# First layer of a two-layer graph network: new distribution of groups and products over the turns, new order within the turns without products

## The chip, the cores and the metric

The kernel runs on one core of one Trainium2 chip. The metric is the device time of one execution in microseconds (us), the median of several runs. The core has five engines with instruction queues of their own: TensorE (PE, matrix products; PEld is its weight load), VectorE (DVE), ScalarE (ACT), GpSimd (POOL) and SyncE (SP). Each works through its queue in order; they are tied together by semaphores alone.

## The reference, cut to what matters

3125 nodes, 103125 edges sorted by destination, 128 features. Two residual layers: an attention layer over 8 heads of 16 features, and a layer that sums by relation (32 types, expressed in 8 bases).

```python
h = relu(layernorm(x))
# layer 1 (attention), per head
hw    = h @ W;  e = leaky_relu(a_src[src] + a_dst[dst])
alpha = softmax of e over the edges of one dst
x     = x + segment_sum(hw[src] * alpha, dst) + bias0
h = relu(layernorm(x))
# layer 2 (relations)
agg[r, n] = sum of h[src] * weight over edges of type r into n
x = x + relu(einsum("rnd,rdf->nf", agg, W_rel) + bias1 + h @ loop)
```

## The kernel before

After a short preparation the kernel writes a table of source rows (`table0`, one row a node) to DRAM, and then works through the edges of the first layer in two ways.

**The dense edges.** The first 256 tiles of 128 edges lie in two windows of 512 destinations. They are handled as 64 *groups* of four tiles. For a group Scalar builds two one-hot arrays (`low_one_hot`, and from group 37 on `high_one_hot`; before that Vector builds the second), TensorE multiplies them (`counted`), and Vector adds the result into a table of edge counts (`count`). When the first 37 groups are in, the first window is complete, and *products* can start: 400 of them, of which the first 189 belong to the first window. For a product Vector writes 128x512 elements into a ring of eight (L1173), TensorE multiplies them (L1652); at the end of 25 products of a head Scalar copies the sum (`dense_sums`, L800). Product 189 and those after it need all 64 groups.

**The sparse edges.** The other tiles are taken eight at a time in 69 *turns*, `t` = 0 to 68. Of each turn GpSimd gathers eight blocks of rows from `table0` by indirect DMA (L669, in a ring of four turns: the gathers of turn t+4 wait for the message of turn t). SyncE fetches the scores of the destinations (`destinations(t + 2)`, ten DMAs, L555 and L559). Scalar turns the destinations into a one-hot array (`one_hot_T(t + 2)`, L763 and L767), TensorE multiplies it with the scores (`scores0(t + 1)`, L1600), Vector makes the messages (`message0(t)`, L1127 and L1130), TensorE sums them into windows (`part_sums(t - 1)`, L1611), Scalar copies the sums (L771), TensorE doubles them (`sums0(t - 1)`, L1618 and L1619), and Vector adds them to the table of sums (`add0(t - 1)`, L1144).

**Blocks.** When a block of 128 destinations is complete, a turn in `START` closes it: TensorE fetches the sums (`block_sums`), Vector divides, adds to `x` and takes statistics (`output_b`), Scalar takes the root (`root_b`, L695); a turn later Vector makes the scales (`scales_b`, L986 and L988), Scalar normalises (`normalise_b`, L821), SyncE stores the row of the second layer's table (`store_b`, L547), TensorE turns and multiplies it (L1693, L1701, L1702) and Scalar copies both results (L827, L835).

`schedule()` fills the list `TURNS`: which groups and products each turn carries, by a budget of "room" for a turn. `DENSE_END` is the turn of the last product, 59 before and after. In the turns behind it Scalar also clears memory for the second layer (`clear`, L808). Every engine's program is one loop over `t` that reads `TURNS`; the order of a turn's steps on an engine is the order in which they are written in that loop. A turn's items are cut in three parts, and steps such as `sums0` stand between the parts.

The second layer begins with 706 gathers on GpSimd (L678), which wait until the second layer's table is stored (`s_tab1`) and the memory is clear.

Of the kernel before, what the change touches and what calls it, by code (L numbers as in the profile page):

```python
# [62 lines left out]
SECOND_WINDOW = INDEX[(H, 0)]  # L63
# [7 lines left out]
WINDOW_READY = 37  # L71
BLOCK_TILE, BLOCK_STEP = 48, 33
# [3 lines left out]
def schedule():  # L76

    todo = [("count", g) for g in range(WINDOW_READY)]
    late = [("count", g) for g in range(WINDOW_READY, CG)]
    for k in range(SECOND_WINDOW):  # L80
        todo.append(("product", k))
        if k % 6 == 5 and late:
            todo.append(late.pop(0))
    todo += late
    todo += [("product", k) for k in range(SECOND_WINDOW, NPROD)]
    turns, at, room = [], 0, 8.3
    for t in range(NS):
        room += 6.1
        turns.append([])
        while at < len(todo) and room > 0:  # L90
            kind, i = todo[at]
            room -= 0.7 if kind == "product" else 1.9 if i < WINDOW_READY else 0.8
            turns[t].append(todo[at])
            at += 1
    assert at == len(todo)
    return turns
# [54 lines left out]
def build(nc, x, src_t, dst_t, dst_r, src_r, typ_r, typ_t, wgt_t, w_att, att_src, att_dst, bias0, basis,  # L151
# [5 lines left out]
    with ctx:  # L157
# [534 lines left out]
        def _(act):  # L692
# [144 lines left out]
            with act.If(general < 1):  # L837
# [10 lines left out]
                for t in range(NS):  # L848
                    if t:
                        part_sums(t - 1)  # L850
                    if t + 2 < NS:
                        one_hot_T(t + 2)
                    if t - 1 in CLEARED:
                        clear(t - 1)
# [18 lines left out]
                    for g in counts_of(t + 1):  # L873
                        if g - LOS <= max(counts_of(t), default=-1):
                            low_one_hot(g)
                            ahead_of = g + 1
                        if g == high_of and g - 2 <= max(counts_of(t), default=-1):
                            high_one_hot(g)
                            high_of = g + 1
                    if t in START:  # L880
                        root_b(START.index(t))
# [86 lines left out]
        def _(dve):  # L968
# [277 lines left out]
            with dve.If(general < 1):  # L1246
# [37 lines left out]
                for t in range(NS):  # L1284
# [5 lines left out]
                    if t - 1 in START:  # L1290
                        scales_b(START.index(t - 1))
                    for n, part in enumerate(parts(t)):
# [15 lines left out]
                    if t and t < NS - 1:  # L1308
                        add0(t - 1)
# [236 lines left out]
        def _(pe):  # L1546
# [158 lines left out]
            with pe.If(general < 1):  # L1705
# [6 lines left out]
                for t in range(NS):  # L1712
# [5 lines left out]
                    if t in START and t > DENSE_END:  # L1718
                        block_sums(START.index(t))
                    if t + 1 < NS:  # L1720
                        scores0(t + 1)
                    if t in START and t <= DENSE_END:
# [140 lines left out]
```

How the kernel before makes its waits and increments, by code:

```python
        @block.sync  # L517
# [8 lines left out]
            sp.dma_start(dst_next[0:P - 1, :], dst_t[1:P, 0:XT]).then_inc(s_edges, 16)  # L526
            sp.dma_start(dst_next[P - 1:P, :], dst_t[0:1, 1:XT + 1]).then_inc(s_edges, 16)
            sp.dma_start(typ_i, typ_t).then_inc(s_edges, 16)
            sp.dma_start(wgt[:], wgt_t).then_inc(s_edges, 16)
            for q in range(4):
                sp.dma_start(comp4[32 * q:32 * q + R, :], w_comp).then_inc(s_const, 16)
            sp.dma_start(basis_sb[:], basis.rearrange("b d f -> d b f")).then_inc(s_const, 16)
            sp.dma_start(loop_sb[:], w_loop).then_inc(s_const, 16)
            sp.dma_start(bias0_b[:], bias0.partition_broadcast(P)).then_inc(s_const, 16)
            sp.dma_start(bias1_b[:], bias1.partition_broadcast(P)).then_inc(s_const, 16)
            sp.wait_ge(s_ea, 2)
            for c in range(NC):
                sp.wait_ge(s_row0, c + 1)
                sp.dma_start(table0[c * CW:c * CW + CW, :].rearrange("(b p) f -> p b f", p=P),
                             hw[:, c * CB:c * CB + CB, :]).then_inc(s_tab0, 16)
            sp.wait_ge(s_flag, 1)
            general = sp.value_load(flag[0:1, 0:1], min_val=0, max_val=1)
            def store_b(p, ordered):
                sp.wait_ge(s_hc, p + NC + 1)
                blk = slice(ORDER[p] * P, ORDER[p] * P + P)
                sp.dma_start(table1[blk, :], h1T[:, blk] if ordered else h1_b).then_inc(s_tab1, 16)
```

## Time and profile before

| what | us |
|---|---|
| median of 3 runs | 1724.76 (1720.45 to 1727.92) |
| the profiled execution | 1713.71 |
| its span in the profile | 1711.9 |
| DVE busy in the span | 1331.6 (78%) |
| PE busy | 1320.7 (77%) |
| POOL busy | 1204.9 (70%) |
| ACT busy | 686.2 (40%) |

An engine's busy share is a mean over stages: the preparation up to 69 us, the first layer to 813 us, and the second layer behind it. What a stage is limited by is read from the waits in that stage.

### The profile page before, as it was taken

The page shows a single profiled execution, that of the slowest core. Times are in us where ns is not written, and L with a number is a line of the kernel's source. Part 1 is how long each engine was busy: PE and PEld are TensorE (multiplying, and loading weights), DVE is VectorE, ACT ScalarE, POOL GpSimd, SP SyncE. Part 2 cuts the span into 40 slices and gives each one's busy share as a digit, 9 for nine tenths or more (in the row PEclk, how much of TensorE's full clock was granted, in tenths as well). Part 3 has the DMA queues.
Part 4 walks back from the last instruction along what each step waited for, and adds up shares of the span by engine and source line. Part 5 has one row for each costly group of instructions (what it writes and reads, how often), then busy time and mean ns, then how long its engine had stood idle before and what let it go on. Part 6 is the DMA issues. An engine that isn't in the chain of part 4 may idle for free.

```text
span 1711.9 us, 28114 instructions
## 1 busy us (share of the span) xinstructions
PE 1320.7 (77%) x8020; PEld 785.5 (46%) x8020; DVE 1331.6 (78%) x2700; ACT 686.2 (40%) x1723; POOL 1204.9 (70%) x1276
## 2 busy tenths in 40 slices
PE   4276777777789989744588888888887888888886
PEld 2123322223233333333366666565665666556665
DVE  7668877766799999633799888878787888887884
ACT  3467779688422222333433332233223332233321
POOL 3277777766677777771777777777777777777774
PEclk8667799888999999855799999999999999999998
DMA  3233333222233333331332332333233322332231
GB/s 108 72 74 73 73 76 78 72 63 63 64 77 78 79 78 79 78 74 28 81 81 75 84 74 73 82 82 76 74 77 83 81 73 74 82 81 77 73 78 47
DMA packets 144215, 128.17 MB, mean 75 GB/s; under 512 B 54323, under 2 KB 122675, under 8 KB 144052
## 3 DMA queue, kind: packets, MB, share of 16 engines
q0 software_dynamic: 40192, 86.90, 21.2%
q1 hardware_dynamic: 103428, 39.31, 8.8%
q8 instruction: 68, 1.11, 0.3%
q14 instruction: 95, 0.78, 0.2%
q10 hardware_dynamic: 432, 0.07, 0.0%
HBM read 120.92 MB, written 5.22 MB: 74 GB/s over the span
## 4 chain that ended last, share of the span: by engine, by line
POOL 36%; issue 15%; DVE 11%; PE 4%; SPq 2%; ACT 2%; DVEq 1%; DMA 1%; POOLq 0%; ACTq 0%
POOL work L678 36%; DVE big L1173 5%; PE ps L1652 1%; SPq L559 1%; PE ps L1778 1%; ACT big L808 1%; DVE work L1130 1%; SPq L557 1%; DVE work L1402 1%; DVEq L1137 1%; DMA w_sb<-vtab 1%; DVE keep L1119 0%; SPq L555 0%; DVE big L1144 0%; DVE big L1423 0%
## 5 line engine op out<-in xcount | busy, mean ns | idle before, releaser
L678 POOL DMA_INDIRECT work<-table,src_i x706 | 667.6, 946 | 247.9 <-issue 214.5
L669 POOL DMA_INDIRECT work<-table,src_i x550 | 522.4, 950 | 235.4 <-issue 163.8
L1778 PE MATMUL ps<-keep,work 128*128 128x384 bf16 x2525 | 462.2, 331 | 50.4 <-DVE work L1402 50.4
L1778 PEld LDWEIGHTS ps<-keep,work 128*128 128x128 bf16 x2525 | 246.7, 102 | 208.8 <-DVE work L1402 70.9
L1652 PE MATMUL ps<-big 128*17 128x512 f32 x800 | 284.7, 632 | 37.9 <-DVE big L1173 37.6
L1791 PE MATMUL ps<-work 128*128 128x128 f32 x1616 | 223.2, 297 | 92.4 <-DMA work<-table,src_i 89.3
L1173 DVE SCALAR_TENSOR_TENSOR big<-ps,big 128x512 f32<-128x512 f32 x400 | 270.3, 742 | 0.4 <-issue 0.3
L1791 PEld LDWEIGHTS ps<-work 128*128 128x128 f32 x1616 | 211.1, 209 | 115.8 <-issue 95.6
L1402 DVE TENSOR_TENSOR work<-selfs,ps 128x640 bf16<-128x640 int16 x250 | 197.9, 815 | 16.7 <-PE ps L1778 15.8
L1423 DVE TENSOR_TENSOR big<-big,ps 128x128 f32 x404 | 116.3, 288 | 113.8 <-PE ps L1791 73.2
L1402 DVE TENSOR_TENSOR work<-zl,ps 128x640 bf16<-128x640 int16 x255 | 199.0, 814 | 4.4 <-PE ps L1778 3.6
L922 ACT ACTIVATE ohT<-typ_f,row_f 128x128 f32<-128x128 int32 x202 | 70.0, 394 | 319.0 <-PE ps L1766 306.0
L913 ACT ACTIVATE selfs<-dstb,node_f 128x128 int16<-128x128 int32 x250 | 78.5, 389 | 206.5 <-DMA dstb<-src_r 170.8
L1387 DVE TENSOR_TENSOR work<-oh,ps 128x1024 f32<-128x1024 f32 x101 | 122.7, 1215 | 0.3 <-issue 0.3
L1652 PEld LDWEIGHTS ps<-big 128*17 128x17 f32 x800 | 45.1, 98 | 165.5 <-DVE big L1173 105.9
L1631 PE MATMUL ps<-big 128*128 128x500 bf16 x256 | 88.9, 489 | 31.8 <-issue 23.4
L913 ACT ACTIVATE zl<-dstb,node_f 128x128 int16<-128x128 int32 x255 | 79.8, 388 | 56.5 <-DVE work L1402 55.5
L763 ACT ACTIVATE ohT<-dstb,big 128x128 f32<-128x128 int32 x138 | 47.8, 394 | 118.6 <-DMA w_sb<-vtab 102.8
L1130 DVE TENSOR_TENSOR work<-work,ps 128x1088 f32<-128x1088 f32 x69 | 88.8, 1287 | 2.4
L1144 DVE TENSOR_TENSOR big<-big,ps 128x64 f32 x138 | 30.4, 220 | 74.5 <-PE ps L1619 49.1
L1611 PE MATMUL ps<-work,keep 128*32 128x136 f32 x1104 | 73.4, 307 | 15.6 <-DVE big L1144 13.2
L779 ACT ACTIVATE big<-big,zl 128x128 bf16<-128x128 int16 x256 | 81.4, 388 | 5.1 <-PE ps L1631 2.8
(189 smaller groups left out, 1396.5 us busy)
## 6 DMA issues: line engine op xcount, KB each, us to landing
work<-table,src_i POOLq DMA_INDIRECT x1256
typ_f<-typ_r SPq DMA_DIRECT2D x202, 64.0 KB
dstb<-dst_r SPq DMA_DIRECT2D x138, 64.0 KB
w_sb<-vtab SPq DMA_DIRECT2D x552, 1.0 KB
dstb<-src_r SPq DMA_DIRECT2D x101, 64.0 KB
table<-big SPq DMA_DIRECT2D x5, 360.0 KB, 3.8
out<-work SPq DMA_DIRECT2D x25, 64.0 KB
table<-keep SPq DMA_DIRECT2D x23, 64.0 KB
```

The source lines that it names most:

```text
L669: nc.gpsimd.indirect_dma_start(out=g0[:, gi % SL, t, :], out_offset=None, in_=table0, in_offset=bass.IndirectOffsetOnAxis(ap=src_i[:, tile ...
L678: nc.gpsimd.indirect_dma_start(out=g1[:, s, t, :], out_offset=None, in_=table1, in_offset=bass.IndirectOffsetOnAxis(ap=src_i[:, gi * G + t ...
L913: last = nc.scalar.activation(srcx[s % 2][:, c, :], srcb[:, s % 2, :], ACT.Identity, scale=-1.0, bias=node_f[:, c * CB:c * CB + 1])
L1130: nc.vector.tensor_tensor(out=msg[:, s % 2].rearrange("p t (h c) -> p t h c", h=H), in0=g0[:, s, :, 0:ROWF].rearrange("p t (h c) -> p t h ...
L1173: nc.vector.scalar_tensor_tensor(out=ring[:, k % RING, :], in0=bank(2 + n % SPREADS, DW), scalar=hw[:, b, ROWF + h:ROWF + h + 1], in1=cnt[ ...
L1387: nc.vector.tensor_tensor(out=sel1[:, s], in0=oh1[:].unsqueeze(2).to_broadcast([P, G, B, W1]), in1=bank(5, G * B).rearrange("p (t b) -> p ...
L1402: nc.vector.tensor_tensor(out=ohx[:, c % OHS], in0=srcx[s % 2][:, c, :].unsqueeze(1).to_broadcast([P, CB, P]), in1=block_p, op=ALU.is_equa ...
L1423: nc.vector.tensor_tensor(out=table, in0=table, in1=bank(2 + s % 2, B * W1, k * B * W1).rearrange("p (b w) -> p b w", b=B), op=ALU.add).th ...
L1631: last = mm(cols(count_bank(g) * 512, CN), lo1h[:, g % LOS, j, :], rhs[:, g % 2, j, :], start=(j == 0), stop=(j == S0 - 1))
L1652: mm(ps[32 * q:32 * q + HF, 6 * 512:6 * 512 + DW], hw[:, b, h * HF:h * HF + HF], ring[:, k % RING, :], start=(b == 0), stop=(b == NB - 1)) ...
L1778: last = mm(cols((6 + s % 2) * 512, 3 * D), ohx[:, c % OHS, j, :], split[:, b].rearrange("p k c -> p (k c)"), start=(b == 0), stop=(b == N ...
L1791: last = mm(cols((2 + s % 2) * 512 + t // S1 * B * W1, B * W1), g1[:, s, t, :], sel1[:, s % 2, t].rearrange("p b w -> p (b w)"), start=(t ...
```

## The change

`schedule()` is written anew. The groups before the first product keep their 29 places in turns 1 to 9 (three or four a turn). Turns 10 to 36 then get seven products and one group each, the group behind the fourth product. The other 211 products are spread evenly over turns 37 to 59 (nine or ten each). Before, turns 10 to 32 carried the 27 late groups in positions that drifted, four of the turns (14, 19, 23 and 28) two groups and 19 one; turns 33 to 36 had none, and turns 37 to 59 had 197 products, with five in the last.

In the turns behind `DENSE_END` three engines take steps in another order: Scalar does `one_hot_T(t + 2)` and `clear(t - 1)` at the end of its turn, behind the normalising and the two copies; Vector does `add0(t - 1)` ahead of `output_b(t)`; TensorE does `block_sums` behind `scores0(t + 1)`. By the new table some blocks also start a turn later (those that started in turns 39 to 51).

```diff
+LAST_DENSE = 59
 def schedule():
-    todo = [("count", g) for g in range(WINDOW_READY)]
+    first = [("count", g) for g in range(WINDOW_READY)]
     late = [("count", g) for g in range(WINDOW_READY, CG)]
-    for k in range(SECOND_WINDOW):
-        todo.append(("product", k))
-        if k % 6 == 5 and late:
-            todo.append(late.pop(0))
...
-            room -= 0.7 if kind == "product" else 1.9 if i < WINDOW_READY else 0.8
...
+    products = [("product", k) for k in range(NPROD)]
+    turns = [first[:8]]
+    for lo, hi in ((8 + 29 * k // 9, 8 + 29 * (k + 1) // 9) for k in range(9)):
+        turns.append(first[lo:hi])
+    each = SECOND_WINDOW // len(late)
+    for k, group in enumerate(late):
+        turns.append(products[k * each:k * each + 4] + [group] + products[k * each + 4:k * each + each])
+    left = products[len(late) * each:]
+    n = LAST_DENSE + 1 - len(turns)
+    for k in range(n):
+        turns.append(left[len(left) * k // n:len(left) * (k + 1) // n])
+    return turns + [[] for _ in range(NS - len(turns))]
 # Scalar
-                    if t + 2 < NS:
+                    if t + 2 < NS and t <= DENSE_END:
                         one_hot_T(t + 2)
-                    if t - 1 in CLEARED:
-                        clear(t - 1)
...
+                    if t + 2 < NS and t > DENSE_END:
+                        one_hot_T(t + 2)
+                    if t - 1 in CLEARED:
+                        clear(t - 1)
                     if t in START:
                         root_b(START.index(t))
 # Vector
                         scales_b(START.index(t - 1))
+                    if DENSE_END < t < NS - 1:
+                        add0(t - 1)
...
-                    if t and t < NS - 1:
+                    if 0 < t <= DENSE_END:
                         add0(t - 1)
 # TensorE
-                    if t in START and t > DENSE_END:
-                        block_sums(START.index(t))
                     if t + 1 < NS:
                         scores0(t + 1)
-                    if t in START and t <= DENSE_END:
+                    if t in START:
                         block_sums(START.index(t))
```

Scalar's queue around turn 22 of the kernel before, which makes the one-hots of turn 23's two groups (`L779` to `L792`, once for each group) between the copy of the looped block (`L835`) and the copy of the part sums (`L771`):

```order
L835 COPY hl<-ps 128x128
L779 ACTIVATE big<-big,zl 128x128 x4
L783 ACTIVATE big<-big 128x512
L788 ACTIVATE big<-big 128x500 x4
L792 ACTIVATE big<-big 128x2000
L779 ACTIVATE big<-big,zl 128x128 x4
L783 ACTIVATE big<-big 128x512
L788 ACTIVATE big<-big 128x500 x4
L792 ACTIVATE big<-big 128x2000
L771 COPY work<-ps 128x136
```

The same place of the changed kernel, where line numbers are three lower:

```order
L832 COPY hl<-ps 128x128
L776 ACTIVATE big<-big,zl 128x128 x4
L780 ACTIVATE big<-big 128x512
L785 ACTIVATE big<-big 128x500 x4
L789 ACTIVATE big<-big 128x2000
L768 COPY work<-ps 128x136
L760 ACTIVATE ohT<-dstb,big 128x128 x2
L764 ACTIVATE ohT<-ohT 128x256
```

One group's one-hots now stand between two copies of part sums in every one of these turns, never two.

Scalar's queue in one of the turns without products, before: copy of the part sums, one-hot of the destinations two turns on, clearing, normalising, two copies, root:

```order
L771 COPY work<-ps 128x136
L763 ACTIVATE ohT<-dstb,big 128x128 x2
L767 ACTIVATE ohT<-ohT 128x256
L808 ACTIVATE big<-ones 128x3200
L821 ACTIVATE keep<-xs,nmr,rinv 128x128
L827 COPY work<-ps 128x128
L835 COPY hl<-ps 128x128
L695 ACTIVATE rstd<-mv,eps_t 128x1
```

And in the changed kernel:

```order
L768 COPY work<-ps 128x136
L818 ACTIVATE keep<-xs,nmr,rinv 128x128
L824 COPY work<-ps 128x128
L832 COPY hl<-ps 128x128
L760 ACTIVATE ohT<-dstb,big 128x128 x2
L764 ACTIVATE ohT<-ohT 128x256
L805 ACTIVATE big<-ones 128x3200
L692 ACTIVATE rstd<-mv,eps_t 128x1
```

The normalising and the copies (L821, L827, L835; now L818, L824, L832) moved ahead of the one-hot and of the clearing.

Vector's queue in such a turn of the changed kernel, from the message on; `big<-big,ps` is `add0`, which stood behind the last row before, and `xs<-xs,work` belongs to `output_b`:

```order
L1127 TENSOR_TENSOR ps<-work,ps 128x64
L1130 TENSOR_TENSOR work<-work,ps 128x1088
L1119 TENSOR_TENSOR keep<-keep,iota 128x256
L986 RECIPROCAL rinv<-rstd 128x1
L988 SCALAR_TENSOR_TENSOR nmr<-mv,rinv 128x1
L1137 TENSOR_LOAD first
L1137 ISA x2
L1137 TENSOR_LOAD first
L1137 ISA x2
L1144 ISA
L1144 TENSOR_TENSOR big<-big,ps 128x2x32
L1144 ISA
```

The block's output now follows the two additions and not the scales.

## Rows read from the trace of the kernel before

**Rows 1.** The page: the span, and the group of Vector's products (busy, mean ns).

```profile
span 1711.9 us, 28114 instructions
...
L1173 DVE SCALAR_TENSOR_TENSOR big<-ps,big 128x512 f32<-128x512 f32 x400 | 270.3, 742 | 0.4 <-issue 0.3
```

**Rows 2.** Waits of GpSimd over the span: us in total, times, longest.

```profile
POOL work L678 <- issue: 214.5, 704, 0.3
...
POOL work L678 <- DMA table<-keep: 33.0, 1, 33.0
POOL work L669 <- DVE work L1130: 24.3, 12, 5.5
```

**Rows 3.** The first layer's gathers: durations min/median/max ns, first and last start.

```profile
L669 POOL DMA_INDIRECT work<-table,src_i x550: 938/944/1346, 69.5 to 779.2; - x184
```

**Rows 4.** Timeline of Vector: start us, us; L1127 opens a turn's message.

```profile
197.23 0.22 DVE L1127 TENSOR_TENSOR ps<-work,ps 128x64 f32<-128x64 f32 x1
...
234.56 0.22 DVE L1127 TENSOR_TENSOR ps<-work,ps 128x64 f32<-128x64 f32 x1
...
250.25 0.22 DVE L1127 TENSOR_TENSOR ps<-work,ps 128x64 f32<-128x64 f32 x1
...
323.65 0.22 DVE L1127 TENSOR_TENSOR ps<-work,ps 128x64 f32<-128x64 f32 x1
...
338.03 0.22 DVE L1127 TENSOR_TENSOR ps<-work,ps 128x64 f32<-128x64 f32 x1
...
399.11 0.22 DVE L1127 TENSOR_TENSOR ps<-work,ps 128x64 f32<-128x64 f32 x1
...
411.24 0.22 DVE L1127 TENSOR_TENSOR ps<-work,ps 128x64 f32<-128x64 f32 x1
...
445.01 0.22 DVE L1127 TENSOR_TENSOR ps<-work,ps 128x64 f32<-128x64 f32 x1
...
460.21 0.22 DVE L1127 TENSOR_TENSOR ps<-work,ps 128x64 f32<-128x64 f32 x1
...
495.47 0.22 DVE L1127 TENSOR_TENSOR ps<-work,ps 128x64 f32<-128x64 f32 x1
...
704.45 0.23 DVE L1127 TENSOR_TENSOR ps<-work,ps 128x64 f32<-128x64 f32 x1 [0.66 <-DMA work<-table,src_i]
...
798.57 0.22 DVE L1127 TENSOR_TENSOR ps<-work,ps 128x64 f32<-128x64 f32 x1
```

**Rows 5.** Waits of Vector between 197 and 490 us, the longest.

```profile
DVE big L1144 <- PE ps L1619: 38.5, 11, 7.0
```

**Rows 6.** Timeline of Scalar in turns 22 and 23.

```profile
340.48 1.28 ACT L779 ACTIVATE big<-big,zl 128x128 bf16<-128x128 int16 x4
...
352.78 0.26 ACT L771 COPY work<-ps 128x136 f32<-128x136 f32 x1
```

**Rows 7.** Chain of work that ended last, 690 to 816 us, shares by line.

```profile
by line: issue 14.1%; SPq L559 14.1%; ACT big L808 13.6%; SPq L557 8.9%; DMA w_sb<-vtab 7.5%; SPq L555 5.9%; ACT ohT L763 3.3%; DVE big L1173 3.0%; PE ps L1611 2.7%; ACT keep L821 2.2%; DVE work L1130 2.1%; PE ps L1675 1.8%; PE ps L1618 1.6
```

**Rows 8.** Timeline of SyncE's issues (SPq) and Scalar in turns 64 and 65.

```profile
764.50 0.35 SPq L547 DMA_DIRECT2D table<-keep  x1
...
774.41 0.69 ACT L763 ACTIVATE ohT<-dstb,big 128x128 f32<-128x128 int32 x2 [6.13 <-DMA w_sb<-vtab]
...
775.46 1.89 ACT L808 ACTIVATE big<-ones 128x2048 f32<-128x2048 f32 x1
777.25 0.48 ACT L821 ACTIVATE keep<-xs,nmr,rinv 128x128 f32<-128x128 f32 x1
777.76 0.35 SPq L547 DMA_DIRECT2D table<-keep  x1
...
780.17 0.27 ACT L835 COPY hl<-ps 128x128 f32<-128x128 f32 x1 [1.60 <-PE ps L1702]
```

**Rows 9.** One stretch, L1652 alone: PE busy, PEld busy, PEclk, DMA share, GB/s.

```profile
456.00:459.00 3.00, 1.89 (x2) 0.14 (x2) 0.50 0.19 41
```

**Rows 10.** One stretch, all engines: PE, PEld, DVE, ACT, POOL busy, PEclk, DMA.

```profile
490.00:697.00 207.00, 187.35 (x1030) 69.00 (x1030) 197.73 (x398) 47.23 (x136) 156.70 (x166) 1.00 0.34 78
```

More of the change, by code:

```diff
@@ L76, in schedule @@
 def schedule():
-    todo = [("count", g) for g in range(WINDOW_READY)]
+    first = [("count", g) for g in range(WINDOW_READY)]
     late = [("count", g) for g in range(WINDOW_READY, CG)]
-    for k in range(SECOND_WINDOW):
-        todo.append(("product", k))
-        if k % 6 == 5 and late:
-            todo.append(late.pop(0))
[L84 to L91, printed above, removed]
-            room -= 0.7 if kind == "product" else 1.9 if i < WINDOW_READY else 0.8
[L93 to L96, printed above, removed]
+    products = [("product", k) for k in range(NPROD)]
[10 more added lines that the diff above has]
+    return turns + [[] for _ in range(NS - len(turns))]
 TURNS = schedule()
```

## The prediction

> **What bounds the kernel now.** I read the waits of GpSimd first, since a stage that only issues gathers can't be sped up elsewhere. In the second layer GpSimd waits for nothing but its own issue, 704 times 0.30 us [rows 2]; no edit touches that layer, and it begins 33.0 us after the last gather of the first, when the last block is stored. So whatever ends the first layer earlier ends the kernel earlier by as much, and nothing else does.
>
> In the first layer 550 gathers start between 69.5 and 779.2 us [rows 3]. GpSimd was held 24.3 us in 12 waits for Vector's messages [rows 2], the ring of four turns being full; less the 0.30 us of issue that each of these gaps has anyway, 20.7 us. Unheld, gathers start (709.7 - 20.7) / 549 = 1.255 us apart, 10.04 us a turn. That is the pace below which no turn helps, and two things are lost against it: the 20.7 us, and what the last turns add. In turn 60 Vector had caught up with the gathers, since its message waited for their data at 704.45 [rows 4]: gather 488 starts at 69.5 + 20.7 + 487 x 1.255 = 701.4 and ends at 702.3, 2.1 us ahead. In turn 68 the last gather ended at 780.1, but the message began at 798.57 [rows 3, 4]: 18.4 us behind, 16.3 more than needed. The limit of the whole change is therefore 20.7 + 16.3 = 37.0 us: message 68 could begin at 761.6.
>
> Why Vector falls behind is seen twice. In turns 10 to 36 Vector waited 38.5 us, in 11 waits, at the addition of sums (L1144) for TensorE's doubling of them [rows 5]. The doubling waits for Scalar's copy, and that stood behind the one-hots of two groups, 340.48 to 352.78: 12.3 us, 6.15 a group [rows 6]. The message of the next turn stands behind the addition. In the turns without products the chain of waits goes through SyncE's ten loads, the one-hot and the clearing [rows 7]. One lap: SyncE stores a row at 764.50 and only then issues the next loads; Scalar gets them at 774.41, after 6.13 us of waiting, makes the one-hot, clears, normalises at 777.25, and SyncE stores the next row at 777.76 [rows 8]. That lap of 13.26 us is longer than the gathers' 10.04.
>
> **The change, part by part.**
>
> *Groups and products in turns 10 to 36.* These 27 turns took 495.47 - 197.23 = 298.2 us, 11.05 each [rows 4]. No turn has two groups now. What a turn of seven products and one group takes is not in the trace as such, so I bound it. Turns 10 to 13, one group each and no double behind them but the last, took (234.56 - 197.23) / 4 = 9.33. Turns 10 to 32 took 262.98; the four double turns, first of them 15.69 and last 12.13, took 58.17 together, which leaves 10.78 for each of the 19 single ones. But two of these have no counterpart now: turn 22 (323.65 to 338.03, 14.38), whose end makes the one-hots of a double turn, and turn 32 (445.01 to 460.21, 15.19), whose group comes second in its turn, before Scalar can have it ready. The other 17 took 10.31. I take 10.3, the row nearest in kind, though turns then had eight products rather than seven half the time. So turn 37 starts at 197.2 + 27 x 10.3 = 475.3. The ring doesn't hold GpSimd as long as message 37 is over when the gathers of turn 41 could start, 69.5 + 328 x 1.255 = 481.1; 10.4 a turn is about the point where holding begins. Forecast: held for 0 to 3 us, not 20.7.
>
> *Products moved behind.* The 14 products that leave these turns are not free. Turns 37 to 59 took 704.45 - 495.47 = 209.0 with 197 products, and there Vector is busy 197.7 of 207 us [rows 4, 10], so each moved product adds its own 0.742 [rows 1]: 209.0 + 14 x 0.742 = 219.4, or 9.54 a turn, still under 10.04. Turn 60 starts at 475.3 + 219.4 = 694.7. Its gathers, unheld, would allow 704.45 - 20.7 = 683.8. So Vector is 10.9 us behind there, where it was level before. Part of the gain of the first edit is given back here, and the turns without products decide whether it is kept.
>
> *Order of the last turns.* With the normalising ahead of the one-hot, SyncE's store doesn't wait for its own next loads to land, and the lap is cut. What is left on Scalar is one turn's own work: normalising to the end of the second copy 3.2 (777.25 to 780.44), one-hot 1.05, clearing 1.8 here and more where the area is larger, root and copy of sums about 0.6 [rows 6, 8], some 7 to 8. On SyncE it is the issue of ten loads, at most the 9.9 from its store to the data, less the landing. I take 8.5, bounded by 7 and by 10.04, at which it no longer catches up. From 694.7, eight turns of 8.5 end at 762.7, just over the limit of 761.6; with the last message behind an addition that needs the clearing of its turn I add 2 us: message 68 at about 764.6, 34.0 earlier than 798.57. At 10.04 it would be 775.0, 23.6 earlier.
>
> *Waits that the order adds.* On Vector the block's output and the next message now stand behind an addition that waits for TensorE's doubling; on TensorE the block's sums, the turning and the looped product stand behind the scores, which wait for Vector's message of the same turn; on Scalar the one-hot stands behind a normalising that waits for Vector's scales. Each closes over two turns, as one-hot and loads are two turns ahead and scores one, and the message needs none of them in its own turn. The cover is the 1.5 us a turn between 8.5 and 10.04; without it each costs at most that much in nine turns, 14 us, and the sum comes to the 775.0 above or a little behind it. Blocks that start a turn later, and groups 8 to 36 spread otherwise over the same nine turns, I cost at nothing: the blocks are stored tens of turns before they are read, and the number of groups up to turn 10 is the same.
>
> *TensorE's clock.* Between 490 and 697 us the granted clock was 1.00, the level of 2.4 GHz, with TensorE busy 187.4 of 207 [rows 10]. At 456 to 459, after a wait for Scalar's one-hots, it was 0.50, 1.2 GHz, and two products took 1.89 [rows 9]. The Trainium skill says under "TensorE: Matmul & The Clock Gate", section "HAM oscillation — how this bites in real kernels", that a TensorE that waits for data in each round is throttled again in each; an evened-out turn that waits for gathers would be such a round. The trace bears it out at 456 to 459 and not in the long stretch, where TensorE hardly waits. By that rule turns 37 to 59 would slow down; it is rival D.
>
> **Rivals.**
>
> *A. The middle turns don't get shorter.* The one-hots of 27 groups are the same work, and if the pace stays at 11.05, GpSimd is held 16 us again, turn 37 starts at 495.5, turn 60 at 714.9, message 68 at 782.9: 15.7 saved, 1709. For it: TensorE and Scalar still wait for each other once a turn. Against: the 11 waits of rows 5 gather round double turns.
>
> *B. The last turns keep their pace,* 94.1 us from turn 60 to 68 [rows 4], because another lap takes the place of the one cut (loads that start with the scores). From 694.7 message 68 is at 788.8: 9.8 saved, 1715. This is also the case in which the change of order doesn't do what it says.
>
> *C. Slower: every middle turn becomes as long as the worst run of single groups.* Turns 29 to 32 took (460.21 - 411.24) / 4 = 12.24. There TensorE stood at the group, Scalar at a head's last product or at the looped block, each waiting for the other, and before turns without groups (33 to 36) let it recover; now there are none until 37. At 12.24 turn 37 starts at 527.7, turn 60 at 747.1, message 68 at 815.1: 16.5 lost, 1741. It decides from 11.6 a turn, (798.57 - 68 - 219.4 - 197.2) / 27. Against it: those turns carried eight products, and one followed a double.
>
> *D. TensorE at 1.2 GHz in turns 37 to 59.* Its work there is 187.4 of 207, 8.2 a turn, about 8.8 with the moved products. With a third of it at half clock 11.7 a turn: 269 us in place of 219, message 68 at about 813, 1739. It decides from an eighth of the work at half clock, where 10.04 is passed; but the half microsecond a turn by which 9.54 falls short of 10.04 leaves TensorE nearly as busy as it was at 1.00.
>
> **How the numbers follow.** The sum on the profiled execution: 1713.71 - 34.0 = 1679.7. That execution is 11.05 us below the median of the timed runs (0.6%), which I don't explain; I take the saving from the median: 1724.76 - 34.0 = 1690.8, said as 1691. Chances: forecast 0.74, A 0.10, B 0.08, C 0.04, D 0.04. The range: down to the limit of 37.0 and the 4 us by which the runs before spread, 1684; up to A and a little, 1711, which leaves out most of B, and C and D, 16 in 100. A measurement can tell about 0.5%, 8.6 us, from no change: the forecast is faster, A mostly, B half; so 0.85 faster, 0.07 same, 0.08 slower.
>
> **What would show it.** Right: gathers held by the message under 4 us in all; turn 37 between 465 and 482, turn 60 near 695 or earlier, waits for gathers again in some of the last turns; message 68 near 765 and the second layer's first gather near 779; SyncE's store no longer just behind the clearing. Wrong: Vector still waiting 30 us or more at the addition of sums in the middle (A, C), a lap over 12 us in turns 61 to 68 (B), a granted clock under 0.9 between turns 37 and 59 (D).

## The result, and the profile after

| | before | after |
|---|---|---|
| median of 4 runs, us | 1722.61 (1719.94 to 1727.92) | 1680.70 (1678.17 to 1682.69) |
| ratio, 95% interval | 1 | 0.9752 (0.9721 to 0.9783) |
| the profiled execution, us | 1713.71 | 1678.90 |

The changed kernel is 41.9 us faster by the medians; 1691 was forecast, with a range from 1684. The direction and the way came as forecast; the time lies 3.3 us below the range. From profiled execution to profiled execution the saving is 34.8 us, and 34.0 was worked out. So most of the miss lies between those two pairs of numbers, and the last group of experiments goes there.

The page of after, its span and the group of Vector's products, answering to [rows 1] (line numbers are three lower on Scalar, GpSimd and SyncE, two higher on TensorE):

```profile
span 1677.2 us, 28114 instructions
...
L1173 DVE SCALAR_TENSOR_TENSOR big<-ps,big 128x512 f32<-128x512 f32 x400 | 270.8, 741 | 0.1
```

Waits of GpSimd in after (us in total, times, longest), answering to [rows 2]:

```profile
POOL work L675 <- issue: 215.0, 705, 0.3
...
POOL work L675 <- DMA table<-keep: 17.7, 1, 17.7
...
POOL work L666 <- DVE work L1130: 1.2, 4, 0.3
```

The first layer's gathers in after, answering to [rows 3]:

```profile
L666 POOL DMA_INDIRECT work<-table,src_i x550: 943/947/1358, 67.3 to 757.5; - x184
```

Two rows of waits have moved by the change: the first layer's gathers are held 1.2 us by Vector's messages where it was 24.3, and the second layer begins 17.7 us after the last gather of the first where it was 33.0. Together 38.4, of which 2.5 come back as the issue of gathers that are no longer held (166.3 us over the first layer where it was 163.8). Two more differences are not the change's doing. The first gather starts at 67.3 us where it was 69.5; in four executions of the kernel before it starts at 67.3 to 69.7, so these 2.2 us are chance. And the gathers themselves took a few ns more each in this execution (busy 1208.4 against 1204.9 us over the kernel). With these the rows come to the 34.8 within 1 us.

Timeline of Vector in after, the messages that open turns 10, 37, 60 and 68, answering to [rows 4]:

```profile
195.45 0.22 DVE L1127 TENSOR_TENSOR ps<-work,ps 128x64 f32<-128x64 f32 x1
...
463.22 0.22 DVE L1127 TENSOR_TENSOR ps<-work,ps 128x64 f32<-128x64 f32 x1
...
682.48 0.23 DVE L1127 TENSOR_TENSOR ps<-work,ps 128x64 f32<-128x64 f32 x1 [0.41 <-DMA work<-table,src_i]
...
761.53 0.22 DVE L1127 TENSOR_TENSOR ps<-work,ps 128x64 f32<-128x64 f32 x1
```

Turns 10 to 36 now take 267.8 us (9.92 each) where they took 298.2, turns 37 to 59 take 219.3, and in turn 60 Vector waits for the data of its gathers. From there to turn 68 it waits for them in almost every turn, at 10 us a turn: GpSimd's own pace is the limit.

Scalar and SyncE in a turn of the last stretch of after, answering to [rows 8] (each row: start us, us, what):

```profile
735.53 0.44 SPq L544 DMA_DIRECT2D table<-keep  x1
...
738.94 0.69 ACT L760 ACTIVATE ohT<-dstb,big 128x128 f32<-128x128 int32 x2
...
739.99 1.89 ACT L805 ACTIVATE big<-ones 128x2048 f32<-128x2048 f32 x1
```

The store of the row (L544) leaves ahead of the one-hot and the clearing, and the one-hot starts without the wait for its loads that [rows 8] shows (6.13 us).

### The profile page after: what moved, and what is told of

Its sections match the earlier page's. It is cut to its first block, busy times and chain, and to the rows that moved or that the text cites. A ratio compares the mean times of both kernels' runs of the same rounds, so it can differ in the third digit from the quotient of the medians.

```text
span 1677.2 us, 28114 instructions
## 1 busy us (share of the span) xinstructions
PE 1314.4 (78%) x8020; PEld 777.2 (46%) x8020; DVE 1331.4 (79%) x2700; ACT 683.2 (41%) x1723; POOL 1208.4 (72%) x1276
## 4 chain that ended last, share of the span: by engine, by line
POOL 48%; issue 17%; DVE 4%; PE 2%; DMA 1%; DVEq 0%; ACT 0%; POOLq 0%; SPq 0%
POOL work L675 40%; POOL work L666 9%; DVE big L1173 2%; PE ps L1654 1%; DVE work L1130 1%; DMA work<-table,src_i 0%; PE ps L1791 0%; DVEq L1137 0%; PE ps L1613 0%; DVE keep L1119 0%; DVE big L1144 0%; DVE ps L1127 0%; PE ps L1602 0%; DMA out<-work 0%; PE ps L1620 0%
## 5 line engine op out<-in xcount | busy, mean ns | idle before, releaser
L666 POOL DMA_INDIRECT work<-table,src_i x550 | 523.6, 952 | 212.7 <-issue 166.3
L1654 PE MATMUL ps<-big 128*17 128x512 f32 x800 | 292.3, 619 | 32.1 <-DVE big L1173 32.0
L1633 PE MATMUL ps<-big 128*128 128x500 bf16 x256 | 85.7, 476 | 16.5 <-issue 10.9
L1602 PE MATMUL ps<-w_sb,ohT 128*128 128x32 f32 x276 | 46.6, 294 | 52.6 <-ACT ohT L764 26.8
L1613 PE MATMUL ps<-work,keep 128*32 128x136 f32 x1104 | 77.2, 305 | 9.2 <-DVE big L1144 6.9
```

Source lines behind the costliest of these rows:

```text
L666: nc.gpsimd.indirect_dma_start(out=g0[:, gi % SL, t, :], out_offset=None, in_=table0, in_offset=bass.IndirectOffsetOnAxis(ap=src_i[:, tile ...
L1633: last = mm(cols(count_bank(g) * 512, CN), lo1h[:, g % LOS, j, :], rhs[:, g % 2, j, :], start=(j == 0), stop=(j == S0 - 1))
L1654: mm(ps[32 * q:32 * q + HF, 6 * 512:6 * 512 + DW], hw[:, b, h * HF:h * HF + HF], ring[:, k % RING, :], start=(b == 0), stop=(b == NB - 1)) ...
```

## The experiments

Four questions were open: which of the two parts gives what, which engine's order matters in the last turns (L: Scalar's alone), what lengthened the middle turns (P: two groups in one turn; E, its rival: only an even load counts; Q: the group's place in the turn; K: TensorE's clock), and where the timed runs of before lose more than its profiled execution (H: in the held middle turns). The table holds all 14 runs: time in us (range, number), ratio to the kernel before on the same chip, GpSimd's wait for messages in the profiled execution, and the start of message 68 in it.

| run | time | ratio, 95% interval | held | message 68 |
|---|---|---|---|---|
| e1_before | 1719.3 (1713.6 to 1724.7, 12) | 0.9989 (0.9968 to 1.0010) | 23.0 | 796.9 |
| e2_schedule | 1700.3 (1699.7 to 1702.7, 5) | 0.9879 (0.9846 to 0.9912) | 0.9 | 782.8 |
| e3_order | 1707.5 (1699.0 to 1712.3, 7) | 0.9913 (0.9882 to 0.9944) | 29.4 | 788.6 |
| e4_after | 1681.9 (1680.8 to 1682.2, 5) | 0.9769 (0.9737 to 0.9801) | 1.2 | 761.7 |
| e5_scalar | 1678.0 (1676.0 to 1680.1, 4) | 0.9759 (0.9719 to 0.9798) | 0.3 | 761.5 |
| e6_vector_tensor | 1694.0 (1692.9 to 1701.5, 4) | 0.9862 (0.9817 to 0.9907) | 0.3 | 777.0 |
| e7_pairs | 1793.5 (1786.6 to 1796.9, 4) | 1.0433 (1.0387 to 1.0479) | 108.1 | 870.8 |
| e8_first | 1689.9 (1687.5 to 1693.0, 4) | 0.9825 (0.9783 to 0.9866) | 9.3 | 774.1 |
| e9_look | 1720.5 (1 run) | | 28.0 | 803.1 |
| e10_look | 1721.1 (1 run) | | 31.5 | 803.8 |
| e11_filler | 1724.3 (1718.5 to 1727.3, 12) | 1.0027 (1.0009 to 1.0045) | 29.8 | 805.5 |
| e12_apart | 1799.3 (1794.9 to 1802.5, 4) | 1.0456 (1.0422 to 1.0490) | 122.3 | 885.9 |
| e13_ahead | 1741.9 (1736.1 to 1744.5, 4) | 1.0118 (1.0082 to 1.0154) | 63.6 | 826.5 |
| e14_seven | 1679.2 (1676.6 to 1686.6, 6) | 0.9772 (0.9744 to 0.9800) | 0.6 | 761.1 |

### The two parts apart

e1_before and e4_after are the two kernels again, on one chip with the next two.

> The kernel before once more, for a second trace. Open: the timed runs of the kernel before lie 6 to 14 us above the profiled execution of 1713.7, those of the changed kernel do not (1678 to 1683 about 1678.9). Theory H (held): executions of the kernel before differ in turns 10 to 36, where TensorE, Scalar and Vector wait for each other and how long depends on the granted clock; a trace with a time of 1718 or more then shows GpSimd held 25 to 35 us in place of 20.7, and all else within 3 us. Rival S (start or second layer): held 20 to 22 us as before, and the difference lies before the first gather (69.5 us) or in the 706 gathers of the second layer.

> The changed kernel once more on the same chip, beside its two parts: 1678 to 1683, a ratio of 0.973 to 0.979. If the parts add up, the saving here is that of the two parts together within 3 us; if they cover each other, it is less than their sum, if one makes room for the other, more.

e2_schedule is the new `schedule()` with the old order of the last turns.

```diff
 # e2_schedule, from after
-                    if t + 2 < NS and t <= DENSE_END:
+                    if t + 2 < NS:
                         one_hot_T(t + 2)
+                    if t - 1 in CLEARED:
+                        clear(t - 1)
...
-                    if t + 2 < NS and t > DENSE_END:
-                        one_hot_T(t + 2)
-                    if t - 1 in CLEARED:
-                        clear(t - 1)
...
-                    if DENSE_END < t < NS - 1:
-                        add0(t - 1)
...
+                    if t in START and t > DENSE_END:
+                        block_sums(START.index(t))
```

> The new distribution of groups and products alone, with the old order of the last turns. Forecast's theory: GpSimd held under 4 us, turn 37 near 463 and turn 60 near 683, as in the changed kernel; the lap of loads, one-hot, clearing and store stays at 13 to 15 us in five turns, so turns 60 to 68 take 90 to 95 us and message 68 begins at 773 to 778: 1690 to 1696, that is 27 to 33 us under the median before. With theory H its times spread no more than 5 us, as those of the changed kernel. Rival: the last turns would have caught up with the gathers anyway: message 68 near 762 and 1681.

e3_order is the old `schedule()` with the new order, the same lines the other way round.

> The new order of the last turns alone, with the old distribution. Forecast's theory: GpSimd held 20 us or more as before; turn 60 near 704; message 68 within 4 us behind the last gather, at 780 to 785: 15 to 17 us saved, 1704 to 1708 by the median. With theory H its times spread as widely as those of the kernel before (8 us), rival S: also the times of the other two spread so. Rival: the order moves nothing, since loads still bound the lap: 1720 to 1724.

Waits of GpSimd in e2_schedule:

```profile
POOL work L675 <- DMA table<-keep: 39.3, 1, 39.3
...
POOL work L666 <- DVE work L1127: 0.9, 3, 0.3
```

And in e3_order:

```profile
POOL work L670 <- DVE work L1134: 29.4, 11, 7.1
POOL work L679 <- DMA table<-keep: 17.6, 1, 17.6
```

The distribution ends the holding (0.9 us), and the order shortens the close of the layer (17.6 us). They are not quite independent: with the new distribution alone the close grows from 33.0 to 39.3 us, because the gathers end earlier and the old lap of the last turns stays. There Vector ended 24.7 us behind the last gather (message 68 at 782.8, the last gather at 758.1), which is why e2_schedule gained less than expected. Against the 1722.8 of before there the parts bring 22.5 and 15.2 us, 37.7 together; both in one brought 40.8. These savings hang on the median of before: e1_before, the same kernel on the same chip, lies at 1719.3, and with that as the base each saving is 3.4 us smaller.

The spread came as theory H has it. With the old distribution runs lie 11 to 16 us apart (e1_before, e3_order and the runs of before, 1713.1 to 1728.9), with the new one 1.4 to 4.5 (after, e2_schedule, e4_after). It is no fixed mark of the new one: the four runs of e6_vector_tensor, below, lie 8.6 apart. The trace of e1_before, at 1715.4, was too short an execution to test H itself; e9_look and e10_look do that.

### Whose order matters in the last turns

e5_scalar is after with Vector's and TensorE's old order, e6_vector_tensor is after with Scalar's old order.

```diff
 # e5_scalar, from after
-                    if DENSE_END < t < NS - 1:
-                        add0(t - 1)
...
-                    if 0 < t <= DENSE_END:
+                    if t and t < NS - 1:
                         add0(t - 1)
...
+                    if t in START and t > DENSE_END:
+                        block_sums(START.index(t))
 # e6_vector_tensor, from after
-                    if t + 2 < NS and t <= DENSE_END:
+                    if t + 2 < NS:
                         one_hot_T(t + 2)
+                    if t - 1 in CLEARED:
+                        clear(t - 1)
...
-                    if t + 2 < NS and t > DENSE_END:
-                        one_hot_T(t + 2)
-                    if t - 1 in CLEARED:
-                        clear(t - 1)
```

> The changed kernel with the new order of the last turns on Scalar alone; Vector and TensorE take their steps in the old order. Theory L (lap): it is the one-hot's wait for SyncE's loads, ahead of the normalising that SyncE's store and next loads wait for, that made a lap of 13 us; Scalar's order alone cuts it: turns 60 to 68 take 78 to 81 us, 1680 to 1685. Rival: the addition behind the block's output on Vector is part of the lap, and turns 60 to 68 take 85 to 95 us, 1688 to 1700.

> The changed kernel with the new order of the last turns on Vector and TensorE alone; Scalar keeps the old order. Theory L: the lap stays at 13 to 15 us where a block is stored, turns 60 to 68 take 92 to 97 us, as with the old order on all three, 1697 to 1703. Rival: 78 to 85 us, 1681 to 1688.

Timeline of Scalar and SyncE in e6_vector_tensor:

```profile
730.23 0.35 SPq L544 DMA_DIRECT2D table<-keep  x1
...
739.12 0.69 ACT L760 ACTIVATE ohT<-dstb,big 128x128 f32<-128x128 int32 x2 [5.11 <-DMA w_sb<-vtab]
...
740.17 2.92 ACT L805 ACTIVATE big<-ones 128x3280 f32<-128x3280 f32 x1
...
742.99 0.48 ACT L818 ACTIVATE keep<-xs,nmr,rinv 128x128 f32<-128x128 f32 x1
...
743.49 0.35 SPq L544 DMA_DIRECT2D table<-keep  x1
```

And in e5_scalar:

```profile
727.50 0.35 SPq L544 DMA_DIRECT2D table<-keep  x1
...
732.28 0.69 ACT L760 ACTIVATE ohT<-dstb,big 128x128 f32<-128x128 int32 x2
...
737.68 1.52 SPq L544 DMA_DIRECT2D table<-keep  x1
```

In e6_vector_tensor the lap of [rows 8] is there unchanged, 13.26 us from store to store, and turns 60 to 68 take 95.5 us. In e5_scalar a lap takes 10.2 us there (7.8 to 11.5 in its last turns), the one-hot doesn't wait, and the turns take 77.3 us, at the end level with the gathers (message 68 at 761.5, as in after). L is right: Scalar's order is the whole second part, and Vector's and TensorE's edits cost and bring nothing that these runs can tell.

### What lengthens the middle turns

e8_first puts the group behind the first product of its turn, not behind the fourth.

```diff
-        turns.append(products[k * each:k * each + 4] + [group] + products[k * each + 4:k * each + each])
+        turns.append(products[k * each:k * each + 1] + [group] + products[k * each + 1:k * each + each])
```

> The changed kernel with each of the 27 late groups behind the first product of its turn, not behind the fourth. Theory Q (place): TensorE comes to the group before Scalar has its one-hots, as in turn 32 of the kernel before, and idles; turns 10 to 36 take 11 us or more, held 10 us or more, 1690 to 1705. Rival: the place doesn't matter as long as there is one group a turn: 9.7 to 10.4 a turn, 1679 to 1684.

GpSimd held in e8_first:

```profile
POOL work L666 <- DVE work L1130: 9.3, 5, 3.6
```

Turns 10 to 36 took 10.64 us each, and the kernel took 9.2 us more than after. The place counts, then, as Q says, but a little less than Q expected (11 us a turn, 10 us held).

e7_pairs gives every second turn two groups and the other none, three products apart; e12_apart sets them six apart.

```diff
 # e7_pairs, from after; e12_apart: pair[:1] + mine[:6] + pair[1:] + mine[6:]
+    for k in range(len(late)):
+        mine = products[k * each:k * each + each]
+        pair = late[k:k + 2] if k % 2 == 0 else []
+        turns.append(mine[:2] + pair[:1] + mine[2:5] + pair[1:] + mine[5:])
```

> The changed kernel with the 27 late groups in pairs: two in every other of turns 10 to 36 (third and seventh place), none in those between, still seven products a turn. Theory P (pairs): two groups' one-hots ahead of one copy of part sums, 12.3 us, are what made the middle turns long; turns 10 to 36 take 11 us or more on average, GpSimd is held 10 us or more, and the last turns don't make it up: 1690 to 1705. Rival E (even load): seven products a turn are what shortened them; 9.9 to 10.3 a turn, held under 4 us, 1679 to 1684.

> The changed kernel with the 27 late groups in pairs again, but six products apart (first and eighth place of every other turn), as in the kernel before. With pairs three products apart Vector stood 81 us at the count of a group that TensorE had not reached, a wait which the kernel before hardly has. Theory P: without that wait the two groups' one-hots still cost 11 us or more a turn on average over turns 10 to 36; held 8 us or more, 1688 to 1710. Rival E (even load of seven products): 9.9 to 10.4 a turn, 1679 to 1684.

Both took over 14 us a middle turn, far beyond every expectation, and neither tells what it was made for. Scalar makes the one-hots of turn t+1 ahead only up to the groups that turn t carries; in a turn without a group it made none, and TensorE stood in the next turn for Scalar's last one-hot. Waits of TensorE in the middle turns of e12_apart:

```profile
PE ps L1635 <- ACT big L791: 110.7, 12, 10.9
```

And of e13_ahead, which mends that rule in e12_apart, so that all groups up to turn t count:

```profile
PE ps L1636 <- ACT big L791: 9.1, 5, 2.8
```

```diff
+                    done = max((g for u in range(t + 1) for g in counts_of(u)), default=-1)
                     for g in counts_of(t + 1):
-                        if g - LOS <= max(counts_of(t), default=-1):
+                        if g - LOS <= done:
                             low_one_hot(g)
...
-                        if g == high_of and g - 2 <= max(counts_of(t), default=-1):
+                        if g == high_of and g - 2 <= done:
```

> The pairs of e12_apart (a turn with no group, then one with two, six products apart), and in addition Scalar's rule for making one-hots ahead counts all groups up to the turn and not those of the turn alone, so that in a turn without a group it makes those of the next turn's first group. Theory P (two groups in one turn are what lengthens the middle turns): still at least 11 us a turn from 10 to 36, GpSimd held 10 us or more, 1688 to 1710. Rival (a turn of seven products on the mean is enough, and pairs only were long because nothing was made ahead): 9.9 to 10.4 a turn, held under 4 us, 1679 to 1684 as the changed kernel.

It took 12.4 us a turn and 1741.9: of the 118.6 us that e12_apart takes beyond after, 57.3 went with the missing one-hots, and 61.2 stay with the pairs. It is longer than P expected. The timeline shows how, all engines around turn 18 of e13_ahead:

```profile
290.72 1.26 ACT L778 ACTIVATE big<-big,zl 128x128 bf16<-128x128 int16 x4
...
301.22 1.87 ACT L791 ACTIVATE big<-big 128x2000 bf16<-128x2000 bf16 x1
302.99 0.28 ACT L694 ACTIVATE rstd<-mv,eps_t 128x1 f32<-128x1 f32 x1
...
303.37 0.16 DVE L989 RECIPROCAL rinv<-rstd 128x1 f32<-128x1 f32 x1 [7.34 <-ACT rstd L694]
...
304.38 0.68 DVE L1164 TENSOR_TENSOR big<-big,ps 128x500 f32 x1 [0.64 <-issue]
...
305.20 1.83 PE L1636 MATMUL ps<-big 128*128 128x500 bf16 x4 [8.75 <-DVE big L1164]
...
312.48 0.94 POOL L668 DMA_INDIRECT work<-table,src_i  x1 [6.83 <-DVE work L1133]
```

Two groups' one-hots stand in one piece on Scalar, from 290.72 to 302.99. The root of a block (L694) stands behind them, Vector stands 7.34 us for the root with its additions behind it, TensorE stands 8.75 us for one of these, the message comes late, and GpSimd is held 6.83 us for a message. How much a pair costs hangs on this root. The six turns with two groups that follow a turn in which a block is closed (14, 18, 22, 26, 30 and 34) took 16.5 to 20.7 us each, the other seven 10.9 to 13.5.

e14_seven comes from the other side: the old `schedule()`, with one line changed, and the new order of the last turns.

```diff
-        if k % 6 == 5 and late:
+        if k % 7 == 6 and late:
```

Turns 10 to 36 have 203 products and turn 59 has five, as in the kernel before, and the group's place drifts as there, but one turn has two groups and not four, and the last group comes in turn 35 and not in 32.

> The budget of the kernel before, but a group behind every seventh product and not behind every sixth (one turn with two groups is left of four, and the group's place drifts through the turn as before), with the new order of the last turns: to be compared with e3_order (1707.5, held 29.4, spread 13). Theory P (turns with two groups, and turns in which the group comes so late or early that Scalar's one-hots aren't there): with one double left, held 5 to 18 us, 1685 to 1700, and a spread between the two. Rival (only the even table helps: as long as the place drifts the turns stay long): held 25 us or more, 1700 to 1712, spread over 8 us.

Waits of GpSimd in e14_seven:

```profile
POOL work L679 <- DMA table<-keep: 17.7, 1, 17.7
...
POOL work L670 <- DVE work L1134: 0.6, 2, 0.3
```

1679.2 is the time of after, where e3_order with a group behind every sixth product takes 1707.5 and is held 29.4. That is better than P expected: three turns with two groups less, and the single ones spaced wider, end the holding altogether. Turns 10 to 36 took 10.3 each; the spread is 10 us, five of the six runs within 3.9. So neither the fixed place nor the 14 products that moved is needed: how closely the groups follow each other is what ends the holding. Fewer doubles and wider spacing came together in this run, and which of them does it is not shown. Its one turn with two groups (24) took only 10.7 us, and its longest (22, 23, 26 and 35, at 13.3 to 16.0) have one group each, three of them with the group in second or third place; so the place (Q) may have a part in it beside the doubles.

### Where the timed runs lose more than the profiled one

e9_look and e10_look are the kernel before, profiled again.

> The kernel before, one more execution with its trace. Theory H: whatever its time, time minus the us that GpSimd is held in the first layer is the same within 4 us as in the other traces of this order of middle turns (1713.7 with 24.3, 1715.4 with 23.0), and a slower execution shows turns 27 to 32 longer at a lower granted clock between 400 and 450 us (0.90 and 0.88 in those two). Rival S: the extra time lies before 69 us or behind 813 us.

> As the look before it: a further execution of the kernel before, for the same comparison.

Waits of GpSimd in e1_before, e9_look and e10_look, in this order:

```profile
POOL work L669 <- DVE work L1130: 23.0, 11, 5.5
...
POOL work L669 <- DVE work L1130: 28.0, 13, 7.1
...
POOL work L669 <- DVE work L1130: 31.5, 16, 7.2
```

With the first trace there are four profiled executions of the kernel before:

| execution, us | held, us | difference, us |
|---|---|---|
| 1713.71 | 24.3 | 1689.4 |
| 1715.43 | 23.0 | 1692.4 |
| 1720.52 | 28.0 | 1692.5 |
| 1721.07 | 31.5 | 1689.6 |

The times spread 7.4 us; less the holding, 3.1. H holds for these four within that: the time of an execution follows, roughly, what GpSimd is held in the middle turns. Tracing by itself doesn't make an execution short: two of the four lie at the median of the 69 timed runs of the kernel before on record, 1720.4 (1711.2 to 1728.9).

There are two lengths of turns 26 to 32: 83.9 and 83.8 us in the first two, 90.0 and 89.8 in the others, 89.8 also in e3_order. TensorE's granted clock goes with it. One row of these turns each (length, PE busy, PEld busy, DVE, ACT, POOL busy, clock, DMA share, GB/s), e1_before, then e10_look:

```profile
375.02:458.86 83.84, 61.13 (x319) 22.64 (x318) 56.60 (x107) 58.37 (x113) 53.99 (x57) 0.84 0.26 66
```

```profile
374.38:464.19 89.81, 65.45 (x317) 23.23 (x316) 56.86 (x107) 58.49 (x113) 53.85 (x57) 0.81 0.26 62
```

The first trace has 0.84 too, and e9_look 0.81. TensorE is busy 4.3 us longer with the same products, of the 6.0 by which the turns are longer.

e11_filler asks whether the clock is the cause (K): ten products of 128x128 that nobody reads, ahead of TensorE's doubling of the sums in each of turns 24 to 32.

```diff
+                if 23 <= gi <= 31:
+                    for _ in range(10):
+                        mm(cols(256, P), ident[:], ident[:], start=True, stop=True)
```

> The kernel before with ten more matmuls of 128x128 on TensorE in each of turns 24 to 32, into a piece of PSUM that nobody reads, just ahead of the doubling where TensorE waits for Scalar. They add some 1.7 us of work a turn that nothing needs. Theory K (clock): in those turns TensorE is slow because waiting lowered its clock; kept busy, the granted clock between 350 and 450 us rises from 0.83 to 0.90 towards 0.95 or more, GpSimd is held less (under 18 us), and the median falls to 1705 to 1718 with a smaller spread. Rival W (work): the clock is a companion of the waits and not their cause; the added work makes the turns longer, 1722 to 1740.

The same turns of e11_filler:

```profile
376.12:466.78 90.66, 78.06 (x466) 41.14 (x466) 56.78 (x108) 56.71 (x110) 54.06 (x57) 0.89 0.26 61
```

The clock is at 0.89 and the turns are as long (held 29.8; ratio 1.0027, 1.0009 to 1.0045), where the rival W put it. K had expected 0.95 or more, which the filler did not reach. And in the two traces of the changed kernel these turns take the same time at two clocks, in after and then in e4_after:

```profile
345.30:420.02 74.72, 58.13 (x305) 20.34 (x304) 54.04 (x104) 54.38 (x108) 56.40 (x61) 0.89 0.32 75
```

```profile
348.24:423.09 74.85, 58.27 (x305) 20.28 (x304) 54.03 (x103) 54.38 (x108) 56.55 (x61) 0.86 0.29 74
```

So K is not supported as the only cause. The filler is also work of its own on TensorE, which may have eaten what the clock gave; whether the clock takes part in the longer turns, or only follows the waits, stays open, as does what chooses between the two lengths.

## Where the prediction was right, and the step that failed

**The bound** was right: what ends the first layer earlier ends the kernel earlier. The two losses named, holding in the middle and the last turns, are the two rows that the change moved.

**Turns 10 to 36**: 10.3 a turn forecast, 9.92 measured, so turn 37 at 463.2 and not at 475.3, and holding of 1.2 us (0 to 3 forecast). Of these 12 us 1.8 lie ahead of turn 10, which starts at 195.45 where it was 197.23. The 10.3 was right for what it was read from: e14_seven, with one double and 203 products in these turns, took 10.33. The changed kernel has 14 products fewer there, 14 / 27 x 0.742 = 0.38 us a turn, and 10.33 less that is 9.95. That the two agree so closely is luck: other traces with the same table have 9.93 (e6_vector_tensor) to 10.17 (e2_schedule, e5_scalar). The prediction charged these products to the later turns and didn't take them off the earlier ones. Vector's waits in the middle of after:

```profile
DVE big L1144 <- PE ps L1621: 28.2, 14, 4.3
DVE rinv L986 <- ACT rstd L692: 19.1, 6, 5.2
```

Of the 38.5 us of [rows 5] the first row keeps 28.2, so that this wait as such was not what cost; its longest is 4.3 where it was 7.0. Waits that are spread evenly fit under GpSimd's 10.04 us a turn. The prediction's sign for A or C, 30 us or more there, was a wrong sign: e4_after has 30.9, with GpSimd held 1.2. The number to look at was the holding. A and C did not come.

**Turns 37 to 59**: 219.4 forecast, 219.26 measured, and the clock stayed up (D did not come). The rule of the Trainium skill, "TensorE: Matmul & The Clock Gate", section "HAM oscillation — how this bites in real kernels", did not bear on these turns: TensorE is busy 200.3 of the 219.3 us, and its longest wait is 1.9. The row of that stretch in after:

```profile
463.22:682.48 219.26, 200.34 (x1079) 71.91 (x1078) 208.37 (x419) 48.74 (x140) 165.88 (x176) 0.99 0.34 78
```

The two matmuls of [rows 9] are those of one product and not two products, as the prediction reads them: the pages count 800 of them for 400 products. Neither the sum nor a chance hangs on it.

**The last turns**: 8.5 us unblocked was forecast, for the whole stretch level with the gathers. In after Vector had already caught up with them in turn 58, so the pace was not needed. Where Vector was behind, it can be read: e8_first took 73.7 us for eight turns, 9.2 each, and e7_pairs, e12_apart and e13_ahead 73.2 to 74.1. The term was too small by 0.7. It took 3.2 us from [rows 8] for the way from the normalising to the end of the second copy, and in e8_first that way takes 5.4. Scalar in e8_first:

```profile
740.80 0.25 ACT L768 COPY work<-ps 128x136 f32<-128x136 f32 x1
741.39 0.49 ACT L818 ACTIVATE keep<-xs,nmr,rinv 128x128 f32<-128x128 f32 x1 [0.34 <-DVE nmr L988]
744.65 0.27 ACT L824 COPY work<-ps 128x128 f32<-128x128 f32 x1 [2.77 <-PE ps L1695]
746.52 0.27 ACT L832 COPY hl<-ps 128x128 f32<-128x128 f32 x1 [1.61 <-PE ps L1704]
```

And the first copy in the lap of [rows 8]:

```profile
778.30 0.27 ACT L827 COPY work<-ps 128x128 f32<-128x128 f32 x1 [0.57 <-PE ps L1693]
```

Scalar waits for TensorE ahead of both copies, before as after, but ahead of the first it is 2.77 us in place of 0.57. TensorE's new order can't be the whole reason: e5_scalar, with the old one there, has a wait of 2.76 at this place too.

That error and the one of the middle turns point in opposite ways. Message 68 came at 761.5 where 764.6 was forecast. That it fell on the limit of 761.6 is luck in part: the limit was worked out from a first gather at 69.5, and with the 67.3 of this execution it would be 759.4. B did not come; e6_vector_tensor shows what it would have been (95.5 us from turn 60 to 68).

**The waits that the order adds** were costed at nothing as long as there is slack, and e5_scalar, which has none of them on Vector and TensorE, is as fast. What the moved blocks and groups cost was not measured by itself.

**The step that failed** is in "how the numbers follow": "That execution is 11.05 us below the median of the timed runs (0.6%), which I don't explain; I take the saving from the median". The saving of 34.0 was that of one execution, held 24.3 us, and it was taken from the median of three runs that lay high. The runs show two things in its place.

First, the holding differs from execution to execution. By the four executions above, one at the median of 1722.6 is held some 30 to 33 us (1722.6 less 1689.4 to 1692.5), and the change takes away nearly all of it, so the saving on that median is some 6 to 9 us larger. That the timed runs without a trace are held like the profiled ones is inferred from these four, not seen.

Second, the median of three, 1724.76, lay high, by chance as far as the record tells: the 69 timed runs of the kernel before have 1720.35, and their medians by chip are 1719.3 to 1723.2. By the 1720.35 an execution at the median is held 28 to 31 us.

The miss of 10.1 (1690.8 less 1680.7) divides exactly. By the result's own four runs of before it is 0.8 by which the profiled saving was larger than worked out (the 2.2 us of the earlier start are in it; without them it would have been 1.4 smaller than worked out), 2.15 by which the median of before was lower in this comparison, and 7.1 by which the profiled execution of before lies further below its median (8.9) than that of after below its own (1.8). By the 69 runs the 2.15 becomes 4.4 and the 7.1 becomes 4.8. It is this last part that the holding explains.

The same step made the range's low end: the "limit of 37.0" was that of one execution, one of the shorter ones, and was taken as the limit of all, where the saving between the medians is 41.9, or 39.7 from the 1720.35. The 4 us beneath it were half the spread of three runs (7.5 us) of a kernel whose runs lie 16 us apart.

## What to carry to other kernels

When the profiled execution lies below the median by more than the runs of a steady kernel differ, ask first which wait could vary: if it is the wait that the change removes, the saving has to be counted at the median, where it is larger, and at a median of many runs: the one of three lay 4.4 us high here. For work that one engine makes for another, its spacing counts and not only its amount: two pieces in a row on Scalar make Vector and TensorE wait, because roots and copies for them stand behind. An order by budgets deserves a look for turns that get two of the rare, long items; here one changed line, a group behind every seventh product, was worth as much as the new table.

## What the hardware showed that was not expected

The kernel before has two lengths of the same seven turns, 26 to 32: 83.8 and 83.9 us, and 89.8 and 90.0, with nothing different in the program. The granted clock of TensorE over these turns was 0.84 in the shorter and 0.81 in the longer ones. Products that nobody reads raised it to 0.89 and did not shorten the turns (90.7 us), though they are work of their own. The changed kernel took 74.7 us for these turns at 0.89 in one trace and 74.9 at 0.86 in another.
